# A table of small tasks for each engine, in place of one for all, in a fused attention and mixture-of-experts layer

## What was changed

TASKS gets an engine as part of its key, so each engine has its own step and place for each task. The step orders PE_STEP, ACT_STEP and DVE_STEP become one order for each query tile. TAIL becomes one list for each engine. The steps at which GpSimd prepares the next b's queries and keys, and ScalarE casts them, are changed. For query tiles with one head in a step the ratio is two `tensor_scalar` of one column in place of one `scalar_tensor_tensor` of two. Waits that counted tasks in common order now look up a task's number in TensorE's order. ScalarE, before it overwrites xT, waits for TensorE's `v`.

```diff
-TASKS = {(kind, k, half): [] for kind in range(3) for k in range(NG) for half in ("mid", "end")}
+TASKS = {(kind, engine, k, half): [] for kind in range(3) for engine in ("pe", "act", "dve", "pool") for k in range(NG) for half in ("mid", "end")}
...
-put(MIDDLE, 14, "end", ("project", 1, 1), ("x2", 0, 1))
-put(MIDDLE, 16, "end", ("retake", 0, 1), ("project", 2, 1), ("x2", 1, 1))
...
+put(MIDDLE, "pe", 14, "end", ("project", 1, 1))
+put(MIDDLE, "pe", 15, "mid", ("project", 2, 1))
+put(MIDDLE, "pe", 15, "end", ("retake", 0, 1))
...
+put(MIDDLE, "act", 15, "end", ("x2", 0, 1), ("x2", 1, 1))
+put(MIDDLE, "act", 16, "end", ("retake", 0, 1))
...
+put(MIDDLE, "dve", 15, "mid", ("project", 1, 1))
+put(MIDDLE, "dve", 15, "end", ("project", 2, 1))
...
-PE_STEP = ("bank0", "bank1", "mid", "turn", "weigh", "end")
-DVE_STEP = ("max0", "invert", "max1", "ratio", "diff", "out", "tasks")
-ACT_STEP = ("lagging", "first", "tasks", "second")
+PE_STEP = (
+    ("bank0", "turn", "mid", "bank1", "end", "weigh"),
+    ("bank0", "bank1", "turn", "mid", "end", "weigh"),
+    ("bank0", "bank1", "turn", "mid", "end", "weigh"),
+    ("bank0", "bank1", "mid", "turn", "weigh", "end"),
+)
+ACT_STEP = (
+    ("mid", "lagging", "first", "end", "second"),
+    ("lagging", "mid", "end", "first", "second"),
+    ("lagging", "first", "mid", "second", "end"),
+    ("lagging", "first", "second", "mid", "end"),
+)
+DVE_STEP = (
+    ("mid", "max0", "invert", "ratio", "end", "max1", "out", "diff"),
+    ("max0", "max1", "invert", "ratio", "diff", "out", "mid", "end"),
+    ("max0", "invert", "ratio", "max1", "diff", "mid", "end", "out"),
+    ("max0", "invert", "ratio", "max1", "mid", "diff", "out", "end"),
+)
...
-    ("retake", 3), ("logits", 3), ("top", 0), ("choose", 0), ("last_gate", 0), ("rank", 0), ("last_up", 0), ("ids", 0), ("ids", 1), ("ids", 2),
-    ("ids", 3), ("gate", 0), ("last_hid", 0), ("tables", 0), ("last_gate", 1), ("last_up", 1), ("last_hid", 1), ("tables", 1), ("last_gate", 2),
...
+    "dve": [
+        ("drain", 0), ("drain", 1), ("drain", 2), ("drain", 3), ("drain", 4), ("drain", 5), ("drain", 6), ("stat", 2), ("stat", 3), ("mean", 0),
+        ("var", 0), ("project", 0), ("project", 1), ("project", 2), ("project", 3), ("top", 0), ("choose", 0), ("rank", 0), ("tables", 0),
+        ("tables", 1), ("gate", 0), ("last_hid", 0), ("last_hid", 1), ("last_hid", 2), ("last_hid", 3), ("last_down", 0), ("last_down", 1),
+        ("last_down", 2), ("last_down", 3),
+    ],
...
-PREP_FIRST = [-5, -5, -4, -4, 4, 6, 7, 8, 11, 11, 12, 16, 18, 19, 20, 22, 25, 30]
-PREP_LATER = [5, 6, 8, 8, 11, 11, 13, 15, 16, 16, 17, 19, 22, 24, 24, 25, 27, 30]
-CAST_FIRST = [(0, 0, 0), (7, 1, 0), (14, 0, 1), (16, 1, 1), (18, 0, 2), (25, 1, 2)]
-CAST_LATER = [(13, 0, 0), (18, 1, 0), (18, 0, 1), (22, 1, 1), (25, 0, 2), (30, 1, 2)]
+PREP_FIRST = [2, 2, 2, 9, 10, 10, 19, 20, 21, 23, 23, 25, 26, 31, 34, 34, 36, 37]
+PREP_LATER = [2, 2, 6, 10, 12, 12, 15, 16, 16, 19, 20, 23, 24, 25, 25, 29, 29, 30]
+CAST_FIRST = [(3, 0, 0), (11, 1, 0), (13, 0, 1), (18, 0, 2), (26, 1, 1), (33, 1, 2)]
+CAST_LATER = [(11, 0, 0), (18, 1, 0), (19, 0, 1), (27, 1, 1), (30, 0, 2), (34, 1, 2)]
...
+                if b is not None and k < DC:
+                    act.wait_ge(far_full, FAR_AT["v", b, 0])
...
-                nc.vector.scalar_tensor_tensor(ratio[:, pair, :, 0:heads], total1[:, qt % 2, g:g + 2, r:r + heads], neglam[:],
-                                               inv2[:, pair, :, 0:heads], ALU.mult, ALU.mult).then_inc(ratio_ready, 1)
+                if heads > 1:
+                    nc.vector.scalar_tensor_tensor(ratio[:, pair, :, 0:heads], total1[:, qt % 2, g:g + 2, r:r + heads], neglam[:],
+                                                   inv2[:, pair, :, 0:heads], ALU.mult, ALU.mult).then_inc(ratio_ready, 1)
+                else:
+                    for i in range(2):
+                        ins = nc.vector.tensor_scalar(ratio[:, pair, i, 0:1], total1[:, qt % 2, g + i, r:r + 1], neglam[:],
+                                                      inv2[:, pair, i, 0:1], ALU.mult, ALU.mult)
+                    ins.then_inc(ratio_ready, 1)
```

More of the change, by code:

```diff
@@ L101 @@
[L101 to L112, removed]
@@ L122 @@
[L122 to L132, removed]
@@ L168 @@
[L168 to L177, removed]
@@ L200, with put @@
-MISC_TASKS = ("v", "denom", "mean", "var", "project", "retake", "logits", "rank", "shared_gate", "shared_up", "shared_down", "bias")
-def tasks_at(b, k, half=None):
+TASKS = {(kind, engine, k, half): [] for kind in range(3) for engine in ("pe", "act", "dve", "pool") for k in range(NG) for half in ("mid", "end")}
+def put(kind, engine, k, half, *tasks):
+    TASKS[kind, engine, k, half].extend(tasks)
+put(FIRST, "pe", 5, "end", ("prep", 5, 0))
+put(FIRST, "pe", 6, "mid", ("prep", 6, 0))
+put(FIRST, "pe", 7, "mid", ("denom", 0, 0))
@@ new lines @@
+put(FIRST, "pe", 9, "mid", ("prep", 7, 0))
+put(FIRST, "pe", 15, "mid", ("denom", 1, 0))
+put(FIRST, "pe", 30, "end", ("bias", 0, 0))
+put(FIRST, "pe", 31, "end", ("denom", 2, 0))
+put(FIRST, "act", 6, "mid", ("prep", 5, 0))
+put(FIRST, "act", 7, "mid", ("prep", 6, 0))
+put(FIRST, "act", 8, "mid", ("denom", 0, 0))
+put(FIRST, "act", 9, "end", ("prep", 7, 0))
+put(FIRST, "act", 16, "mid", ("denom", 1, 0))
+put(FIRST, "act", 29, "end", ("bias", 0, 0))
+put(FIRST, "act", 32, "mid", ("denom", 2, 0))
@@ new lines @@
+put(FIRST, "dve", 26, "end", ("stat", 0, 0))
+put(FIRST, "dve", 33, "mid", ("stat", 1, 0))
+put(FIRST, "pool", 42, "end", ("residual", 0, 0))
+put(MIDDLE, "pe", 0, "mid", ("v", 0, 0))
+put(MIDDLE, "pe", 0, "end", ("prep", 0, 0), ("prep", 1, 0))
+put(MIDDLE, "pe", 2, "mid", ("prep", 2, 0))
+put(MIDDLE, "pe", 2, "end", ("prep", 3, 0))
+put(MIDDLE, "pe", 4, "end", ("prep", 4, 0))
+put(MIDDLE, "pe", 5, "end", ("denom", 3, 1))
+put(MIDDLE, "pe", 6, "end", ("prep", 5, 0))
+put(MIDDLE, "pe", 7, "mid", ("prep", 6, 0))
@@ new lines @@
+put(MIDDLE, "pe", 7, "end", ("denom", 0, 0), ("prep", 7, 0))
+put(MIDDLE, "pe", 9, "mid", ("mean", 0, 1))
+put(MIDDLE, "pe", 10, "mid", ("var", 0, 1))
+put(MIDDLE, "pe", 11, "end", ("project", 0, 1))
+put(MIDDLE, "pe", 14, "mid", ("denom", 1, 0))
+put(MIDDLE, "pe", 14, "end", ("project", 1, 1))
+put(MIDDLE, "pe", 15, "mid", ("project", 2, 1))
+put(MIDDLE, "pe", 15, "end", ("retake", 0, 1))
+put(MIDDLE, "pe", 18, "mid", ("logits", 0, 1), ("project", 3, 1))
+put(MIDDLE, "pe", 18, "end", ("retake", 1, 1))
@@ new lines @@
+put(MIDDLE, "pe", 19, "end", ("logits", 1, 1))
+put(MIDDLE, "pe", 22, "mid", ("retake", 2, 1))
+put(MIDDLE, "pe", 24, "end", ("logits", 2, 1))
+put(MIDDLE, "pe", 25, "mid", ("retake", 3, 1))
+put(MIDDLE, "pe", 26, "mid", ("logits", 3, 1))
+put(MIDDLE, "pe", 27, "mid", ("shared_gate", 0, 1))
+put(MIDDLE, "pe", 28, "end", ("rank", 0, 1))
+put(MIDDLE, "pe", 29, "mid", ("shared_up", 0, 1))
+put(MIDDLE, "pe", 29, "end", ("shared_gate", 1, 1))
+put(MIDDLE, "pe", 30, "end", ("shared_up", 1, 1))
+put(MIDDLE, "pe", 32, "mid", ("shared_gate", 2, 1), ("denom", 2, 0))
@@ new lines @@
+put(MIDDLE, "pe", 33, "end", ("shared_up", 2, 1))
+put(MIDDLE, "pe", 34, "mid", ("shared_gate", 3, 1), ("shared_up", 3, 1))
+put(MIDDLE, "pe", 36, "mid", ("shared_down", 0, 1))
+put(MIDDLE, "pe", 38, "mid", ("shared_down", 1, 1))
+put(MIDDLE, "pe", 40, "end", ("shared_down", 2, 1))
+put(MIDDLE, "pe", 43, "end", ("shared_down", 3, 1))
+put(MIDDLE, "act", 0, "end", ("v", 0, 0))
+put(MIDDLE, "act", 1, "mid", ("prep", 0, 0), ("prep", 1, 0))
+put(MIDDLE, "act", 2, "mid", ("prep", 2, 0))
+put(MIDDLE, "act", 2, "end", ("prep", 3, 0))
@@ new lines @@
+put(MIDDLE, "act", 4, "end", ("prep", 4, 0))
+put(MIDDLE, "act", 5, "mid", ("denom", 3, 1))
+put(MIDDLE, "act", 6, "mid", ("prep", 5, 0))
+put(MIDDLE, "act", 7, "mid", ("denom", 0, 0))
+put(MIDDLE, "act", 7, "end", ("prep", 6, 0))
+put(MIDDLE, "act", 8, "mid", ("prep", 7, 0))
+put(MIDDLE, "act", 9, "mid", ("centre", 0, 1))
+put(MIDDLE, "act", 10, "mid", ("scale", 0, 1))
+put(MIDDLE, "act", 10, "end", ("centre", 1, 1))
+put(MIDDLE, "act", 11, "mid", ("scale", 1, 1))
+put(MIDDLE, "act", 14, "end", ("denom", 1, 0))
@@ new lines @@
+put(MIDDLE, "act", 15, "end", ("x2", 0, 1), ("x2", 1, 1))
+put(MIDDLE, "act", 16, "end", ("retake", 0, 1))
+put(MIDDLE, "act", 17, "end", ("logits", 0, 1))
+put(MIDDLE, "act", 18, "end", ("retake", 1, 1))
+put(MIDDLE, "act", 19, "mid", ("logits", 1, 1))
+put(MIDDLE, "act", 19, "end", ("x2", 2, 1))
+put(MIDDLE, "act", 21, "end", ("retake", 2, 1))
+put(MIDDLE, "act", 22, "end", ("x2", 3, 1))
+put(MIDDLE, "act", 23, "end", ("logits", 2, 1))
+put(MIDDLE, "act", 24, "mid", ("retake", 3, 1))
+put(MIDDLE, "act", 25, "end", ("logits", 3, 1))
@@ new lines @@
+put(MIDDLE, "act", 26, "mid", ("shared_gate", 0, 1))
+put(MIDDLE, "act", 29, "end", ("top", 0, 1), ("shared_gate", 1, 1))
+put(MIDDLE, "act", 31, "mid", ("shared_gate", 2, 1))
+put(MIDDLE, "act", 31, "end", ("denom", 2, 0))
+put(MIDDLE, "act", 32, "mid", ("gate", 0, 1))
```

(174 more changed lines are left out.)

96 lines of the change are left out of this document (25 added, 71 removed).

## The computation

```python
# x: (4, 512, 256) f32; 16 heads, 4 key/value heads, each head two 16-wide halves
q1, q2, k1, k2 = rope(...)                      # DH = 16
a1 = softmax(q1 @ k1.T / 4 + causal_mask)       # f32
a2 = softmax(q2 @ k2.T / 4 + causal_mask)
out = (a1 - lam * a2) @ v                       # v: 32 wide
out = groupnorm_per_token_and_head(out) * gn_w + gn_b
x = layernorm(x + out @ Wo)
# top-1 of 8 experts, F = 512
gate = sigmoid(max_e (x @ router_w.T))
routed = sum_e where(id == e, silu_mul((x*gate) @ w_gate_up[e]) @ w_down[e], 0)
shared = silu_mul(x @ shared_gate_up) @ shared_down
x = layernorm(x + routed + shared)
```

## Where the time went without the edit

| | |
|---|---|
| time, median of 3 | 762.28 us (760.48 to 762.99) |
| span of the profiled execution | 758.0 us |
| busy PE / DVE / ACT / POOL | 631.4 / 522.8 / 479.3 / 269.7 us |
| attention steps, about 60 to 560 us | PE, DVE and ACT all busy above 80% |
| what is left after the last step | about 560 to 606 us |
| expert tiles | about 618 us to the end |

### One profiled run, no edit

The page is one execution under the profiler, slowest core; times in us unless marked ns, Lnnn a source line. Parts: engine busy times, 40 slices in busy tenths (PEclk is TensorE's granted clock), DMA queues, the critical chain, the costliest instruction groups (busy, mean ns, idle before and its releaser), DMA issues. The chain is left out here.

```text
span 758.0 us, 14532 instructions
## 1 busy us (share of the span) xinstructions
PE 631.4 (83%) x4778; PEld 428.1 (56%) x4778; DVE 522.8 (69%) x1246; ACT 479.3 (63%) x1460; POOL 269.7 (36%) x388
## 2 busy tenths in 40 slices
PE   6657787798787999968799966789976989999993
PEld 3324444464453466536445744554655479999992
DVE  2829999969699887869888977888762313434342
ACT  2558999898687779978777998687763311111110
POOL 0075451122586310436840100103002235666653
PEclk9877899999698999958989998999997899999997
DMA  4498057510012593000159670001000176877720
GB/s 144 113 353 242 22 120 116 114 24 0 1 29 50 127 180 70 2 0 1 29 119 163 98 242 1 1 29 36 1 29 1 54 268 220 303 264 247 253 71 0
DMA packets 54506, 78.42 MB, mean 103 GB/s; under 512 B 10231, under 2 KB 41725, under 8 KB 52608
## 3 DMA queue, kind: packets, MB, share of 16 engines
q1 hardware_dynamic: 45728, 64.50, 32.5%
q10 hardware_dynamic: 4880, 6.16, 2.7%
q0 software_dynamic: 3824, 6.83, 2.7%
HBM read 58.06 MB, written 22.15 MB: 106 GB/s over the span
## 5 line engine op out<-in xcount | busy, mean ns | idle before, releaser
L1218 ACT ACTIVATE w_exp<-banks_ps,mneg 128x256 f32<-128x256 f32 (+3 forms) x512 | 272.2, 566 | 29.8 <-DVE mneg L1438 27.4
L1438 DVE TENSOR_REDUCE mneg<-banks_ps 128x1 f32<-128x384 f32 (+3 forms) x352 | 213.4, 628 | 14.8 <-PE banks_ps L865 14.4
L863 PE MATMUL banks_ps<-w_exp 96*128 96x256 bf16 (+3 forms) x512 | 128.7, 320 | 60.0 <-ACT w_exp L1218 52.7
L863 PEld LDWEIGHTS banks_ps<-w_exp 96*128 96x128 bf16 x512 | 45.4, 102 | 134.9 <-ACT w_exp L1218 85.7
L1218 ACT ACTIVATION_READ_ACCUMULATOR w_exp<-banks_ps,mneg 128x1 f32 x512 | 121.3, 241 | 0.0
L1468 DVE SCALAR_TENSOR_TENSOR w_exp<-w_exp,ratio 128x128 f32<-128x128 f32 (+3 forms) x172 | 104.8, 635 | 2.1
L865 PE MATMUL banks_ps<-mask,identb 128*128 128x128 bf16 (+2 forms) x352 | 91.0, 258 | 0.0
L1078 PE MATMUL banks_ps<-tables,w_exp 128*128 128x128 f32 x736 | 85.9, 275 | 0.0
L1078 PEld LDWEIGHTS banks_ps<-tables,w_exp 128*128 128x128 f32 x736 | 84.1, 192 | 0.1
L884 PE MATMUL banks_ps<-ident,w_exp 128*128 128x128 f32 x429 | 73.1, 293 | 2.1 <-ACT logits L1179 1.1
L884 PEld LDWEIGHTS banks_ps<-ident,w_exp 128*128 128x128 f32 x429 | 53.2, 153 | 18.6 <-issue 9.6
(11 more groups left out here) (166 smaller groups left out, 1204.7 us busy)
## 6 DMA issues: line engine op xcount, KB each, us to landing
w_exp<-w_up_in SPq DMA_DIRECT2D x23, 1024.0 KB
w_exp<-q_parts SPq DMA_DIRECT2D x96, 128.0 KB, 7.3
slot_tokens<-x ACTq DMA_DIRECT2D x1, 4864.0 KB, 28.4
work<-x_in SPq DMA_DIRECT2D x8, 512.0 KB, 8.9
w_exp<-w_down_in SPq DMA_DIRECT2D x8, 512.0 KB, 8.7
q_parts<-w_exp SPq DMA_DIRECT2D x6, 512.0 KB
w_exp<-k_parts SPq DMA_DIRECT2D x18, 128.0 KB
gated_rows<-work SPq DMA_DIRECT2D x4, 512.0 KB, 6.8
```

Source lines behind the costliest of these rows:

```text
L863: nc.tensor.matmul(o[:, n], q_stack[0:KROWS, qt, (2 * g + s) * 4 + r + n, :], k_stack[0:KROWS, b % 2, 2 * g + s, 0:qt + 1, :], start=(n == ...
L1218: ins = nc.scalar.activation(probs[:, K % NPROB, s, n * w:(n + 1) * w], here[:, n * w:(n + 1) * w], ACT.Exp, bias=mneg[:, (2 * K + s) % 6, ...
L1438: nc.vector.tensor_reduce(out=mneg[:, (2 * K + s) % 6, 0:heads], in_=bank_of("bank", b, 2 * k + s)[:, 0:heads * w].rearrange("p (r k) -> p ...
```

## Timing with the edit

New time over old: 0.961, so faster.

The changed kernel takes 735.42 us (median of 4 runs, 725.93 to 740.01) against 762.17 us before (760.48 to 762.99). The ratio is 0.961, with a 95% interval of 0.9547 to 0.9672: faster by 26.8 us by the medians and by 29.7 us by the ratio. The run of 740.01 us is a slow one and the ratio leaves it out; the other three of the changed kernel still lie 10.2 us apart, those of before 2.5 us.

What follows compares the result with a forecast made beforehand. The prediction took no engine as the limit alone in attention: engines wait for each other in a ring. From 762.3 us it took 10 us for attention waits and 4 us for the tail, giving 748 us, between 730 and 766.

Steps and rivals of the forecast that it cites:

- waits of order: Attention steps: engines run programs in order, so a misplaced task holds back maxima or exponentials; some 25 of 150 us idle.
- the waits in attention: Attention steps: places per engine return a quarter of VectorE's 40.3 us wait before the reciprocal, 10 us.
- the tail: After the ranks: VectorE does both table parts ahead of the shared expert's products; 5 us, counted as 4 us.
- the split ratio: Ratio in attention steps: two short instructions for one, counted as nothing.
- The strongest way to the other side: Second b's start: late preparation stalls TensorE, or places block exponentials; VectorE's wait grows 20 us, 778 us; slower: 0.22.

## Review

### Why the prediction was wrong

The kernel took 735.4 us and 748 was predicted, with 730 to 766. The direction was right, and so was the mechanism named first, waits of order in the attention steps. The gain was 26.8 us by the medians and 29.7 us by the ratio of the runs, and not 14. Two terms of the sum were off, the waits in attention (10 us) and the tail (4 us), and two changes that were put at nothing, the cast steps and the split ratio, had a price.

**The main cause.** The gain is idle time in the attention steps: it comes from where the small tasks, and the casts of the next sequence's queries and keys, stand in each engine's own program. With the task tables for each engine put alone into the kernel before, it took 747.3 us in place of 761.9, 14.6 us less. The changed kernel with GpSimd's preparation steps of before took 733.3 us with the new cast steps and 752.7 us with the old ones, a difference of 19.4 us. The two belong together: the tables alone made the first sequence 6.8 us longer, as a cast that stayed where it was waited 4.44 us for preparation that the tables had moved later. Which engine's table gives how much was not run. Between equal points of the second to fourth sequences the span went from 277.2 to 258.3 us, with VectorE busy 231.8 us before and 231.2 us after.

**The term for the waits in attention was sized too small.** This is the step that failed. The prediction took a quarter of VectorE's 40.3 us before the reciprocal, 10 us, and argued that the reciprocal waits for the same exponentials, and that its order with the second maximum stays as it was in query tiles 2 and 3. That order hardly matters: put in alone it took the kernel from 761.9 to 758.2 us. The wait ends with ScalarE's exponentials, and what delays those is what stands ahead of them in ScalarE's program. ScalarE ran all its tasks between its two exponentials, and stood idle for 3.00 us ahead of one gate scaling there, which needs the gate that VectorE computes in the same step (timelines of ScalarE and VectorE in the kernel before):

```profile
388.19 1.71 ACT L1161 ACTIVATE work<-x,gate 128x256 f32<-128x256 f32 x4 [3.00 <-issue]
389.80 0.67 ACT L1218 ACTIVATE w_exp<-banks_ps,mneg 128x512 f32<-128x512 f32 x1
...
388.00 0.16 DVE L1625 TENSOR_SCALAR gate<-gate 128x4 f32<-128x4 f32 x1
```

The profile names no releaser for that wait, but the gate ends at 388.16 us and the scaling starts at 388.19. The second exponential of the step comes only after the 3.00 us of waiting and 1.71 us of gate work. The kernel before has four such waits, 8.4 us in all. The changed one has the scaling a step behind VectorE's gate and waits once, 1.7 us:

```profile
ACT work L1299 <- DVE gate L1759: 1.7, 1, 1.7
```

Attention is 24.9 us shorter in the trace of the changed kernel. VectorE's wait before the reciprocal fell from 40.3 to 11.6 us, by 28.7 us and not by 10, while its wait for score banks rose by 11.2 us, from 4.3 to 15.5. That the reciprocal waits for the same exponentials was true, but they themselves came sooner.

**The cast steps were not in the sum.** The prediction looked at the preparation lists only as a risk at the second sequence's start. In the kernel before, the first cast waits 3.24 us for GpSimd with exponentials behind it, and VectorE stands 5.87 us (timelines of ScalarE and VectorE in the kernel before):

```profile
51.98 1.04 ACT L1127 CAST w_exp<-w_exp 128x1024 bf16<-128x1024 f32 x1 [3.24 <-POOL w_exp L576]
56.35 0.20 DVE L1446 RECIPROCAL inv<-total 128x8 f32<-128x8 f32 x1 [5.87 <-ACT w_exp L1218]
```

In the changed kernel the cast at step 3 has no wait, and query tile 0 of the first sequence takes 12.8 us in place of 21.5. Some 6 us of that belong to the casts: with GpSimd's steps and the casts of before in the changed kernel, tile 0 took 19.0 us and the kernel 752.7 us; with the new casts beside GpSimd's steps of before, 12.5 us and 733.3 us. GpSimd's steps, moved or not, made no measurable difference beside the new casts.

**The tail's 4 us did not come.** The tables came out 4.9 us sooner after the ranks, as read. But the row numbers of the first gather are fetched only when the token numbers are scattered too, 46.8 us after the last maximum in the kernel before and 46.9 us in the changed one. The prediction had let the store of the gated rows limit that gather, and not the scatter. Then TensorE, which had waited 1.81 us for the gathered rows, waits 1.03 us for the last shared sum, until 592.24 us. With the common tail put back into the changed kernel it took 733.3 us, no more than the 735.4. Shortening one of two joined inputs is worth nothing when the other comes last.

**The ratio was not nothing.** The prediction counted two short instructions for one as free. With the single instruction put back into the changed kernel it took 726.2 us, 9.2 us less by the medians and some 5 us less by the ratios; the two intervals just overlap. A pair takes 0.38 us to the next start, the single instruction 0.25 us, 64 times on an engine that was busy for 135.92 of 150 us, which would make 8.3 us; the traces don't show that it comes from there. The split does remove long calls: the pair's 128 instructions took 0.240 to 0.275 us each, while the single instruction before took up to 2.236 us beside GpSimd's operations. "SBUF — State Buffer" in the Trainium skill (section "Who interferes with whom") says that a VectorE instruction with two SBUF inputs contends with a GpSimd instruction that reads SBUF; the trace agrees in the two longest calls, of 2.24 and 2.05 us, which each ran beside four of GpSimd's operations on SBUF of 2.54 us together. But only 15 of the 88 calls took over 0.3 us. The second of the two (timelines of VectorE and GpSimd in the kernel before):

```profile
385.00 2.05 DVE L1455 SCALAR_TENSOR_TENSOR ratio<-total,neglam,inv 128x2 f32<-128x2 f32 x1
385.10 2.54 POOL L578 TENSOR_TENSOR w_exp<-w_exp 128x256 f32<-128x256 f32 x4
```

It stands ahead of the gate at 388.00 us in VectorE's program, and so it is a part of ScalarE's wait of 3.00 us for that gate.

**The strongest way to the other side** was a stall at the second sequence's start and a growing wait, 778 us. The wait shrank. In the changed kernel's profile query tile 0 of the second sequence did take 19.2 us against 15.5 before, and TensorE stands 2.78 us there ahead of a transposition, with no releaser in the profile:

```profile
155.52 0.66 PE L1022 MATMUL banks_ps<-ident,w_exp 128*128 128x128 f32 x4 [2.78 <-issue]
```

With the single ratio, and the same preparation steps, that tile took 15.5 us without the wait; with GpSimd's preparation steps of before and the new casts it took 19.3 us with it. So late preparation does not explain it. What does stays open, as do the 10 us between three runs of the changed kernel.

The parts nearly add up: 14.6 from the tables, 3.7 from the order of score pieces, 17.3 from the casts and preparation, less 9.2 for the ratio, and about 0 for the tail, make 26.4 us of the 26.8 measured. They were taken from different starting kernels, some by adding and some by undoing, and by the ratios of the runs in place of the medians they make some 32 us against 29.7. That the sum by medians closes is partly luck.

### What to carry to other kernels

Where several engines are each busy for 80% and none is the limit, read for each engine what stands ahead of the critical instruction in its own program: a small task with a late input costs its wait on top of its length. Give a task its own place on each engine, and when tasks move on one engine, move what waits for them on the others as well; here the tables alone lost 6.8 us in the first sequence, and with the casts moved too it became shorter than before. On an engine that is busy for 90% of a stretch, don't count two instructions for one as free, even at 0.13 us. Before a tail's reorder is priced, look up every semaphore that its next transfer waits for.

### What the runs showed of the hardware

A `tensor_scalar` on one column whose two factors are themselves columns in memory was recorded with 0.267 us (median of 128), more than one on one column with a constant, 0.144 us (mean). These are durations; from its start to the next instruction's start a pair took 0.38 us, so 0.19 us for each. The lines of the changed kernel from 60 to 520 us (busy, mean ns, idle before):

```profile
L1591 DVE TENSOR_SCALAR ratio<-total,neglam,inv 128x1 f32<-128x1 f32 x120 | 27.1, 267 | 1.9
...
L1684 DVE TENSOR_SCALAR mv<-mv 128x1 f32<-128x1 f32 x12 | 1.7, 144 | 0.0
```

Durations of ScalarE's exponentials in a row can drift while their rate stays the same. In the changed kernel with GpSimd's preparation steps of before and the new casts, they grew from 0.37 us at 44.42 to 0.51 us at 52.32 us, while their starts stayed 0.34 us apart. Read starts, not durations, in such a row.
